# Experts' stage of a four-layer gated kernel: a fetch lead of 16 tiles, and the last fetches alternating with gathers of results

**Profile.** The page is one execution under the profiler, slowest core; times in us unless marked ns, Lnnn a source line. Parts: engine busy times, 40 slices in busy tenths (PEclk is TensorE's granted clock), DMA queues, the critical chain, the costliest instruction groups (busy, mean ns, idle before and its releaser), DMA issues.

```text
span 1276.5 us, 20131 instructions
## 1 busy us (share of the span) xinstructions
PE 1040.7 (82%) x7353; PEld 782.2 (61%) x7353; DVE 782.1 (61%) x2083; ACT 520.7 (41%) x1277; POOL 454.7 (36%) x437
## 2 busy tenths in 40 slices
PE   5898699986989997977898999999998552996920
PEld 4665588875447744754576778886666431885710
DVE  5899422339749766982746665456999621643553
ACT  3576333333437544831525312332776620332300
POOL 0389733200254302423000010000899065545266
PEclk9799899987889998987999999999999765998965
DMA  9400255300000003001000450000231123554353
GB/s 317 169 2 2 80 154 142 99 1 1 1 1 2 2 1 132 2 1 50 1 1 1 126 195 1 1 1 1 81 121 41 66 79 98 155 156 126 101 154 114
DMA packets 59831, 88.59 MB, mean 69 GB/s; under 512 B 21315, under 2 KB 50749, under 8 KB 56925
## 3 DMA queue, kind: packets, MB, share of 16 engines
q1 hardware_dynamic: 52301, 67.05, 16.2%
q0 software_dynamic: 7440, 20.33, 5.8%
HBM read 60.60 MB, written 26.76 MB: 68 GB/s over the span
## 4 chain that ended last, share of the span: by engine, by line
PE 50%; DVE 18%; issue 16%; POOL 8%; ACT 4%; another core or an unknown queue 2%; DMA 1%; SPq 0%; POOLq 0%; DVEq 0%
PE ps L2739 6%; PE ps L1507 5%; PE ps L894 5%; PE ps L2089 4%; PE ps L907 4%; PE ps L2753 3%; POOL pack_F L2998 3%; PE ps L2100 2%; DVE work L1863 2%; DVE work L716 2%; DVE dpack L1846 2%; PE ps L2731 1%; PE ps L408 1%; POOL work L613 1%
## 5 line engine op out<-in xcount | busy, mean ns | idle before, releaser
L2051 POOL TENSOR_TENSOR work<-work 128x512 f32<-128x512 f32 x64 | 65.2, 1041 | 130.2 <-DVE work L1868 130.2
L2739 PE MATMUL ps<-big,work 128*128 x316 | 88.0, 404 | 22.0 <-issue 16.6
L613 POOL TENSOR_TENSOR work<-work 128x624 f32<-128x624 f32 (+1 forms) x64 | 78.3, 1223 | 40.2 <-DVE work L717 39.2
L2900 DVE TENSOR_TENSOR work<-work,ps 128x128 f32<-128x128 f32 x79 | 22.9, 290 | 96.6 <-issue 54.4
L2998 POOL DMA_INDIRECT pack_F<-expert_rows,back_idx x64 | 61.6, 963 | 53.7 <-DVE x L2940 30.4
L1995 ACT ACTIVATE work<-ps,work 128x256 f32<-128x256 f32 x128 | 58.9, 475 | 41.6 <-DVE work L1863 41.6
L2739 PEld LDWEIGHTS ps<-big,work 128*128 128x128 f32 x316 | 57.3, 202 | 29.0 <-issue 24.1
L2990 POOL DMA_INDIRECT hall<-hall_rows,tile_idx x47 | 44.5, 948 | 75.1 <-DVE tile_idx L2896 39.1
L1507 PE MATMUL ps<-work,pack_F 128*128 128x256 f32 x288 | 63.4, 379 | 0.7 <-ACT work L1569 0.7
L525 ACT COPY work<-ps 128x640 f32<-128x640 f32 x64 | 44.3, 692 | 46.8 <-PE ps L408 46.3
L2797 ACT COPY work<-ps 128x256 f32<-128x256 f32 x79 | 29.5, 373 | 80.2 <-PE ps L2731 41.7
(11 more groups left out here) (522 smaller groups left out, 2699.4 us busy)
## 6 DMA issues: line engine op xcount, KB each, us to landing
expert_rows<-work SPq DMA_DIRECT2D x39, 256.0 KB
masked_bias<-hall SPq DMA_DIRECT2D x8, 1232.0 KB, 5.2
dpack<-masked_bias SPq DMA_DIRECT2D x8, 1232.0 KB, 5.3
hall<-in_fside SPq DMA_DIRECT2D x8, 616.0 KB, 7.4
dpack<-in_pack_D SPq DMA_DIRECT2D x1, 4115.0 KB, 16.8
big<-in_w SPq DMA_DIRECT2D x4, 1024.0 KB, 11.4
big<-in_pack_B SPq DMA_DIRECT2D x1, 2052.0 KB, 11.3
pack_F<-in_pack_F SPq DMA_DIRECT2D x1, 2052.0 KB, 24.2
```

What stands on the lines that cost most here:

```text
L613: gp.tensor_tensor(p, p, A["rs"][:, k % 2, :].rearrange("p (h o) -> p h o", o=1).to_broadcast([P, HPC, SK[L]]), ALU.mult).then_inc(s("pn_r ...
L2051: nc.gpsimd.tensor_tensor(LW["p"][:, u, heads, :], LW["p"][:, u, heads, :], LW["rs"][:, u, heads].rearrange("p (h o) -> p h o", o=1).to_br ...
L2739: mm = nc.tensor.matmul(ps[:, GU_B[j % 2], 0:2 * INTER], MW["xT"][:, j % 2, c * P:(c + 1) * P], big[:, bass.ds(at + c * 2 * INTER, 2 * INT ...
```

**Starting point.**

| what | value |
|---|---|
| median of 3 runs | 1279.74 us (1278.41 to 1283.47) |
| profiled execution's own time | 1278.64 us |
| its span | 1276.5 us |
| TensorE busy | 1040.7 us (82%) |
| GpSimd busy | 454.7 us (36%) |
| fetches (L2990), 79 | 1027.8 to 1153.4 us (starts) |
| backs (L2998), 64 | 1160.0 to 1268.8 us (starts) |

**Task.**

```python
logits = einsum('th,eh->te', x, gate_w); probs = softmax(logits)
topk_w, topk_idx = top_k(probs, 4)
topk_w = topk_w / sum(topk_w)
scores = einsum('tk,tke->te', topk_w, one_hot)          # 16 experts
g = einsum('th,ehi->tei', x, w1); u = einsum('th,ehi->tei', x, w3)
expert_out = einsum('tei,eih->teh', silu(g) * u, w2)    # INTER = 128
out = einsum('teh,te->th', expert_out, scores)
x = x + tanh(g_ffn[3]) * out
```

**Modification.** A fetch of tile j waits until tile j - 16 is turned, where before it waited for tile j - 32; the 32 places stay. The first 59 fetches (FETCH_AHEAD = NJ1 + 12) are issued before the wait for the 24 stored pairs, and not all 79; each of the other 20 is then followed by one back. The remaining 12 of the 32 early backs follow.

```diff
+        LEAD = 16
+        FETCH_AHEAD = NJ1 + 12
...
             def fetch(j):
                 g = next(g for g, group in enumerate(FETCH_GROUPS) if j in group)
-                turned = [j - 2 * NT + 1] if j >= 2 * NT else []
+                turned = [j - LEAD + 1] if j >= LEAD else []
                 if j == FETCH_GROUPS[g].start and g >= NFS:
                     turned.append(FETCH_GROUPS[g - NFS].start + 1)
...
             early = [(t, k) for t in range(FIRST_T) for k in range(TOP)]
-            for j in range(NJT):
+            for j in range(FETCH_AHEAD):
                 fetch(j)
             pool.wait_ge(sem("H_step"), 7)
             stored((NJ1 + 1) // 2)
-            for t, k in early:
+            for j in range(FETCH_AHEAD, NJT):
+                fetch(j)
+                back(*early[j - FETCH_AHEAD])
+            for t, k in early[NJT - FETCH_AHEAD:]:
                 back(t, k)
             stored((NJT + 1) // 2)
```

**Forecast.** TensorE should bound the stage at 1.63 us a tile, except in two stretches of back-to-back gathers. From 1280 us, 20 gained in the first burst and 8 lost in the second gave 1268 us, range 1253 to 1282.

**Outcome.** The kernel needs nearly the same time, 0.26% more.

| | before | changed kernel |
|---|---|---|
| median of 32 runs each | 1281.42 us | 1284.82 us |
| profiled execution's own time | 1278.64 us | 1285.27 us |
| its span | 1276.5 us | 1283.1 us |
| TensorE busy | 1040.7 us | 1045.5 us |
| start of the first fetch | 1027.8 us | 1029.6 us |

The ratio is 1.0026, 95% interval 1.0014 to 1.0037: slower by about 3.4 us.

The account below looks back on a forecast made before the run.

Parts of the forecast that it names:

- The first run of fetches: First burst of gathers: the lead of 16 pauses GpSimd at about 1057 us, taking about 20 us off the path.
- The late group of tile 56: Second burst: fetches 59 to 63 come every second gather, the group lands near 1154, tile 56 due 1143: 11 us lost.
- The second wait that was forecast: Second burst: the group of 64 to 71 lands near 1174, TensorE wants it at 1167: 7 us more lost.
- The stall in the second run: Second burst: because the burst is now longer, 5 to 10 us of stall is left besides the waits for late groups.
- The old stall behind the 16 backs: Before the change, 1160.03 to 1178.78, about 18 us; it should partly fall into the waits for late groups.
- 5 to 8 us net: Second burst as a whole: late-group waits and remaining stall set against the old stall, 5 to 8 us lost.
- The closing gathers: After the last tile: the tail of 36 gathers at 1.25 us only moves along.
- The way to the other side: 40 almost unbroken gathers stall TensorE up to fetch 72 and after, costing 25 us or more: 1285 us; slower given 0.11.
- the run itself: While GpSimd issues gathers back to back, the burst itself slows the other engines' supply; TensorE, ScalarE and VectorE nearly stop.

**Why the prediction was wrong.**

The main cause: the alternation puts 32 gathers in one unbroken run, one every 1.25 us, while TensorE still has 25 of the 79 tiles to do. In such a run the hand-offs out of TensorE come late: in the changed kernel the turn of tile 58 ended at 1157.25 and ScalarE, idle from 1162.95, copied it at 1175.97. From tile 56 on the kernel lost 27.2 us more than before, and the shorter lead gained 22.2 us in the first tiles. With the alternation alone the kernel took 1307.07 us, 26.2 us over before; with the shorter lead alone 1260.66 us, 20.2 us under. The change has both, and they cancel: 1284.82 against 1281.42 us.

- **The first run of fetches, forecast -20 us: right.** The forecast was that a lead of 16 pauses GpSimd near 1057 us and two pieces of stall, 10.17 and 9.51 us, go. It paused at 1055.77, and tile 9 came 22.2 us sooner after tile 0 than before.

- **The late group of tile 56, forecast 11 us: right in kind, near in size.** Fetch 63 was issued only after four pairs, and TensorE was due for tile 56 at 1142.87 and began it at 1151.33, 8.5 us late. The second wait that was forecast, 7 us at tile 64, didn't show: TensorE was too far behind by then to need the rows.

- **The stall in the second run, forecast "5 to 10 us besides": the step that failed.** The old stall behind the 16 backs, put at 18 us, was to fall partly into the waits for late groups, and the rest of the stage was to lose 5 to 8 us net. From the time at which tile 56 was due to tile 78 the kernel lost 44.2 us over its calm pace, and before it had lost 17.0: net 27.2 us. Without the 8.5 us of the wait that is 35.7 us of stall and slow tiles, where 5 to 10 were forecast. The waits and the stall don't overlap, they follow each other. The wait for the group ended at 1151.33, the stall began near 1156 and lasted until the run of gathers had been over for 4.6 us, 1182.97. The forecast knew that a longer run holds TensorE longer, and had the numbers for it: before, the run from 1027.8 to about 1077 held it for 30 us. It charged a run of 32 gathers with less stall (5 to 10 us) than it had read behind 16 (18 us).

- **The tail of the loop: not forecast.** The last three fetches stand behind a back that waits for the first added token tile. It went at 1200.49, seven gathers followed at once, and TensorE lost some 5 us at tiles 72 and 73, whose rows had long been there: ScalarE waited 2.55 and 2.61 us for results of TensorE that were done. Seven gathers in a row were enough. With the alternation and the old lead it lost 6 us at the same place.

- **The closing gathers, forecast to move along only: right.** From the turn of the last tile to the end of the span it was 60.5 us before and 60.2 us after.

- **The way to the other side was the one that came.** It was told as "40 gathers in an almost unbroken run stall TensorE at a tile per 10 us", 1285 us. It was given a small chance, though the trace had shown about one tile per 10 us in each such run. With two terms of 20 to 27 us against each other, an error of a quarter in one turns the sign; the forecast of 1268 us ought to have had a larger share on the slow side.

- **The mechanism was read rightly as far as "the run itself", and the rate is what matters.** With the lead of 16 alone, 16 backs 1.25 us apart cost 19.5 us from tile 56 on, 4.5 of them a wait for their rows. The same backs 1.66 us apart cost 6.3, of which 5.6 are that wait; TensorE ran at 1.63 us a tile through them, and the kernel took 1252.95 us. In the changed kernel, spacing the 40 alternating gathers from 1.25 to 1.43 us gave 10 us back (1274.81 us), although GpSimd took longer for them. That the engines' supply of instructions is slowed, as the forecast could be read, is not borne out. In the 33 us of the stall one packet of instructions was moved, and VectorE took ScalarE's results 0.03 us after they were done while it waited 2.2 and 4.6 us for TensorE's. What is slow is the way out of TensorE alone.

- **What stays open.** The runs show that hand-offs out of TensorE come late while gathers are issued every 1.25 us, hardly or not at all at 1.63 to 1.66, and something between at 1.43. They don't show why only TensorE's are late, nor what a gather and TensorE's signals have in common; nor whether the signals were slow or TensorE's operations truly ended late, since the profile models their ends.

**What to carry to other kernels.**

Indirect DMAs issued back to back are not free for the engines that compute: where several follow each other while TensorE, ScalarE and VectorE pass tiles around (seven cost 5 us here), look at the calm pace of a tile and at the pace inside the run. Tie the issue to progress (a short lead) or space it; here a lead of 16 gave 20 us, and a clear of a small tile on GpSimd, 0.55 us, behind each of 16 gathers another 8. When a wait is called "remote", "issue" or unplaced, match each instruction with the one that it waits for, in the order of the program, and look which engine's results are taken late. And don't put a load that the loop needs behind one that the loop can do without: the alternation made both late.

**What the hardware showed unexpectedly.**

The loss depends on the distance between gathers much more steeply than their share of the DMA engines would suggest. That share was 0.27 to 0.46 in the 10 us stretches of a run in which TensorE was busy under 4 us, and 0.46 to 0.69 in the calm ones with fetches. In the depth of a stall a tile takes 8 to 25 us with gathers every 1.25 us; it took some 4.3 us at 1.43 us, and 1.63 us at 1.66 us.

The hand-offs out of TensorE are late in the order in which they were given, as if they stood in a queue. Five operations that TensorE started within 2.1 us were taken by idle engines at 1162.67, 1165.48, 1170.37, 1175.97 and 1182.97. ScalarE's and VectorE's own hand-offs in the same stretch took 0.03 to 0.14 us.

A DMA's signal is on time too. At the end of the changed kernel GpSimd issues 36 backs with no break, and VectorE adds them. The timeline of the two:

```profile
1273.54 2.05 DVE L2942 SCALAR_TENSOR_TENSOR x<-pack_F,work,x 128x256 f32<-128x256 f32 x4 [3.27 <-DMA pack_F<-expert_rows,back_idx]
...
1275.67 0.95 POOL L3000 DMA_INDIRECT pack_F<-expert_rows,back_idx  x1 [0.30 <-issue]
...
1278.48 2.04 DVE L2942 SCALAR_TENSOR_TENSOR x<-pack_F,work,x 128x256 f32<-128x256 f32 x4 [2.89 <-DMA pack_F<-expert_rows,back_idx]
```

The last back starts at 1275.67, and the add begins 2.81 us later. The adds come every 5 us, the time of four gathers, and none is late by several us. So a DMA's release of VectorE is on time in a longer run than the one that held up TensorE's results. Whether TensorE's would be late there isn't shown, as it has nothing left to do.

The Trainium skill, "Perfetto Trace Analysis", section "Summary: the profiler window per engine type", says that the window of a DMA issued by GpSimd ends when the descriptors are written, and that the movement of data is not in it. The trace agrees: 0.95 us of GpSimd, and 2.49 us on the chain from the start of fetch 63 to its landing.
